# Distances on 32x32 blocks, products in spare tiles, and a new order of steps in a one-core kernel of four sublayers

### What does this kernel compute?

```python
# layer 0, experts: for every token, a sum over all 64 with weight 0 for those not chosen
expert_out = vmap(lambda g, u, d: (silu(x @ g.T) * (x @ u.T)) @ d.T)(Wg, Wu, Wd)
out = einsum('eth,te->th', expert_out, rw) + shared

# layer 1, attention: q and v from the normed x; the keys are the q of the last 64 positions
q = relu(einsum('btd,nde->btne', x, enc_q))          # 8 heads of 16
sig = q.mean(1) + 0.5 * q[:, ::8].mean(1)
metric = softplus(base + 0.1 * (gelu(sig @ w1 + b1) @ w2 + b2))
# distance of a query and a key: sum over e of metric * (q - k)^2, to the 64 positions of a window;
# the 32 smallest are weighted by 1 / sqrt(distance), the values summed with them,
# a Hebbian term added, heads gated by the length of the row, and decoded
```

### What was edited?

Distances go by pairs of heads: the queries are kept in one tile Qb for the whole batch, each 32 rows (two heads) times 32 columns (16 queries masked to the even head, 16 to the odd), written by two ScalarE copies a batch instead of eight masked products on VectorE and GpSimd. Each 128x128 matmul becomes four on 32x32 blocks.

```diff
-        rr = [sb(f"rr{i}", [128, T]) for i in range(2)]
-        Qb = [r[:, :].rearrange("p (a c) -> p a c", a=GT) for r in rr]
+        Qb = sb("Qb", [128, 2 * T])
+        rr = [Qb[:, T * i:T * i + T] for i in range(2)]
+        Qb4 = Qb[:, :].rearrange("p (a k t) -> p a k t", k=2, t=TQ)
         Ed = [sb(f"Ed{i}", [128, 2 * GT, WK]) for i in range(2)]
         Wk = [sb(f"Wk{i}", [128, GT, WK]) for i in range(2)]
...
                     mm(t[:, 0:GT * WK], La[:, g, :], flat(Ra[k]), True, False)
                     for i in range(GT):
                         w = slice(g * GT * TQ + TQ * i, g * GT * TQ + TQ * i + WK)
-                        p = mm(t[:, WK * i:WK * i + WK], Qb[k][:, i, :], mk2[:, w], False, i == GT - 1)
+                        for j in range(0, 128, 32):
+                            p = mm(t[j:j + 32, WK * i:WK * i + WK],
+                                   Qb[j:j + 32, 32 * (g * GT + i):32 * (g * GT + i) + 32], mk2[j:j + 32, w],
+                                   False, i == GT - 1)
                     p.then_inc(sems(full(bank("dist", b, g))), 1)
 
...
+            def operands(b):
+                for k, half in enumerate(("even", "odd")):
+                    yield
+                    sc_.wait_ge(empty(bank("enc", b)), nth("enc", b) + 1)
+                    if b == 0:
+                        sc_.wait_ge(full(bank("wp")), nth("wp") + 1)
+                    else:
+                        sc_.wait_ge(full(bank("dist", b - 1, NG - 1)), nth("dist", b - 1, NG - 1) + 1)
+                    act(Qb4[:, :, k, :], kp[:, PADK:].rearrange("p (a t) -> p a t", t=TQ), ACT.Copy,
+                        scale=K(half)).then_inc(sems("qb"), 1)
 
```

```diff
+        early = [mo, yTs[0], yTs[1], ksq, hf, hg, wT[0], wT[1], kp, mk2, Ed[1]]
+
+        def early_tile(t):
+            return (flat(t) if len(t.shape) == 3 else t)[:, 0:T]
+
+        tiles_of = [early_tile(t) for t in early] + [t[:, :] for t in S]
+
+        def product_tile(n):
+
+            return tiles_of[n] if n < len(tiles_of) else S[(n - len(early)) % RING][:, :]
+
+        def tile_free(n):
+
+            return n - RING + 1 if n >= len(tiles_of) else 0
+
+        def weighted_late(n):
+
+            return n < len(early)
+
+        def late_count(n):
+            return sum(weighted(m) and weight_on_vector(m) and weighted_late(m) for m in range(n + 1))
+
         def weighted(n):
             return n % NF >= NF - NR
...
                     t = filled("u", n)
-                    emptied(tt(s[:, :], s[:, :], t[:, :], ALU.mult), "u", n)
+                    emptied(tt(s, s, t[:, :], ALU.mult), "u", n)
 
             def weights():
                 for n in range(total):
                     if weighted(n) and weight_on_vector(n):
                         yield
-                        s, k = S[n % RING], (n % NF - (NF - NR)) // BLOCK
+                        s, k = product_tile(n), (n % NF - (NF - NR)) // BLOCK
                         dve.wait_ge(empty(bank("sp", n // NF, k)), nth("sp", n // NF, k) + 1)
-                        dve.wait_ge("silu", weight_count(n))
-                        if n >= RING:
-                            dve.wait_ge("down", n - RING + 1)
-                        emptied(tt(s[:, :], Rb[k][:, :], ps("g", n)[:, :], ALU.mult), "g", n)
+                        if weighted_late(n):
+                            dve.wait_ge(empty(bank("u", n)), nth("u", n) + 1)
+                            tt(s, s, Rb[k][:, :], ALU.mult).then_inc(sems("tw_v"), 1)
+                            continue
+                        dve.wait_ge("silu", weight_count(n) - late_count(n))
+                        if tile_free(n):
+                            dve.wait_ge("down", tile_free(n))
+                        emptied(tt(s, Rb[k][:, :], ps("g", n)[:, :], ALU.mult), "g", n)
 
             def after_adds(b):
```

```diff
-                dve.wait_ge(*own(tt(tmp, tmp, v, ALU.mult)))
+                if more:
+                    dve.wait_ge(*own(stt(tmp, v, more, tmp, ALU.add, ALU.mult)))
+                else:
+                    dve.wait_ge(*own(tt(tmp, tmp, v, ALU.mult)))
                 return own(stt(y, tmp, 1.5, y, ALU.add, ALU.mult))
...
-                sc_.wait_ge(*own(act(ln1[:, 2:3, :], ln1[:, 0:1, :], ACT.Ln)))
-                act(ln1[:, 2:3, :], ln1[:, 2:3, :], ACT.Exp, scale=-0.5).then_inc(sems("s_rs"), 1)
+                sc_.wait_ge("ld_c", 16)
+                sc_.wait_ge(*own(act(ln1[:, 2, :], mv1[:, :, 1], ACT.Ln, bias=K("eps5"))))
```

```diff
-                tt(PR[:, :], GWk[:, :], wqk[:, 1024:2048], ALU.mult).then_inc(sems("gwp"), 1)
+                for k in range(0, 1024, 256):
+                    p = tt(PR[:, k:k + 256], GWk[:, k:k + 256], wqk[:, 1024 + k:1280 + k], ALU.mult)
+                p.then_inc(sems("gwp"), 1)
```

ORDER is new for all engines. The queue's string, where `v` is a window load (or the store of the values ahead of a batch's eight loads) and `s` a store of the output:

```diff
-        "vvvvvvvvvvvvvvvvvvvvvvvvvvvvvsvsvvvvvsvssss",
+        "vvvvvvvvvvvvvvvvvvvvvvvvvvvvvvssvvvvsvvssss",
```

More of the change, by code:

```diff
@@ L48 @@
[L48 to L52, removed]
-    "dve":
[L54 to L61, removed]
@@ L62 @@
-    "act":
[L63 to L69, removed]
+        "yeyeyeeeeemaeaemaayeeeasssammsmmaeeeeeeemeeeeemeemmumeeameaeeeeemuaemmeueeeueymmyaeememyememeeemeeem"
@@ new lines @@
+        "memeeeeemeeeeemyemeeeeemmmeesmmeemmseemeeeeeeeemmmemseesemeeememeeeeeemmmeyehemyemeemmeeeeymeeeemmhe"
+        "mehhmeeeheemmeeehehmeeemememyeehhemmeaehamdeedmeadeemaemdeeadteeeaeemmamdtedemeemteeeetdemeteemmeeme"
+        "tmeetmeetememtemeeeemmeeaemeetateateeamtmmteseeemesmesemesteeememteemthyeeteeytmmmeeemeemyheehemetem"
+        "ememhehemhhemeeemeyehmhemeaeeeheeeademdmaeedeeaedammdaeeedaetetemmmmetemmdmeeeemeedmtmemeeaetetaeeee"
+        "ataetemmtmemeemeeeteemsteetmseeeeetmtseesmmemeemetmmeteetmeatmeeaeeheeeateaeemmameheeeehaetmamehhemm"
@@ new lines @@
+        "eemhehmemeemhmhmeeaheedmaeeeedeeaeeemdmemdmedaeeetmmmetdfmeeeeedteemmtmeemdeeeemeeetmeeteetemtmmtmee"
+        "eemtmemeetemteemetemeetemeeeemmeeteememmmtmthftftftfhfhhfhffhhfffhhhfdffdddfdftfdfdtdttffttffttfftft"
+        "tfftfttffttftttt",
+    "dve":
+        "yyycyyyyyyyyyeycyyyyyyyeayyyayyyyyyceeyyyyeaemyyamaaemeeaemeemuauumeeumeeumeuuauueumeeameyyyyyeyyyyy"
+        "ymeeyymeyyyeyymyyeemyeemeyyeyymeeyymeemeemeemeemeemeeeemehhhemehhyyemeyyeyyymeyeyyyyyhymyeyemyeyemyh"
+        "hyeyehmehemyhaehhhahemekkkkkkmekeakeakmkkkekekagmeekmkaegemkegaekkmkkkeegkmkkekemgeakemekkemegkkkeak"
+        "gkamkekkgemkyeekyeyegmekyyeghmeheghyyhymheeymeyyhyeyyyygymeyyyeymyyeyyhyhehhmehymeehaehmhaeemhekkkkk"
+        "akkemakeakkekkgkmeekmeakkemaekekakgkmegekmkekakgkekkmgeeakmekgemkekmeekgekmkkkgekemkkgeekegeamaeehhm"
+        "eghhhmaeeeagmheaeameahhehmheaehmhhhehemeemekkakkmekekkkeakgmekkemeekkkkkmkeekgmekmeekgekkgkmkeekgkkm"
+        "ekegkmkeekgkmekemkekgkemekemkeegkkghhhgghhhfhhhhhhhhhkkkkkkfkkkkkgkkkkgkkgkkkkkkkgkfgkkkkkkkkgkkkkgg"
+        "kkgkkgfggg",
@@ new lines @@
+    "act":
+        "yxxyxyeexexcexcxeayaexxysssasexeexexexexaexxexaexexexaueuxxeuuuyexeyxexexexeexxeexxeexxexyexexexyxes"
+        "xesexxeeexxexesexxeexxxexseemexyexxexhyeexxexxehexhhexoexeohxeexhxexehhyxeexhxhhkknkeennaxenkaxxnxkk"
+        "eengeenxxxakknnexxegeenxxexexxegexenngexexaxxeexeaexxeaxgxegesexxsesxexesxeymgexxeygxeyxheexxehxhexe"
+        "xoeoxhehxheehhxxexyehxexhhekexkxnkennkaknxxanknexkeneaegkxxxenenxgeenxxeaxeeaxexagnnxeegxxexexexeexg"
+        "xesxexesgxsxeexexegexsxgemxexxeahaxxeehexexhaooxhexehxheehhaehxexxhhkankkexeaexnexnkxenkexnkneexknxg"
+        "exfkxenengxexnexxexexexexgnxeegneexxxexgxeexgexexexxeeeegmgfhfhhhfhfhfohhhhohkfnnkfkknnknnkkfgnnnknn"
+        "ngfnnfgfngnffggffgg",
@@ L70 @@
     "pool":
[L71 to L74, removed]
+        "lylllllammaallaallalmlalmmlalllmlllmmllyylmllmllmlmlllmylllmlmllmllmllmllmlmllmlllmllyylmllllmlmllhm"
@@ L75 @@
+        "llmllmlylmhlmllmlllqlammllqlaamaallqmllpmallamlqlmqllmllpamlllmqlmlqllmplmllqlmlympllylmllhmlllmlyml"
+        "lhlmlmlllllaqlaammlaqmmallqalmallmalpqlmllqmllplmllmqllmllmlqlplmlqmlllmllpllammllaalaaahmallmhalmll"
+        "lmmllllqmllmlqlmmlqlllmlpllmqmllqmplllmlqlmllmlqplmlmmqphhqqqpqqpqqqp",
 }
@@ L78 @@
 for _n, _w in (("ident", 128), ("bd", 128), ("tri", 64), ("neglo", 1), ("ones", 128), ("heads", 2 * NH + GT * NEAR), ("pick", 128), ("negside", 1),
-               ("eps8", 1), ("even", 1), ("odd", 1), ("sel", 128), ("quarter", 4)):
+               ("eps8", 1), ("even", 1), ("odd", 1), ("sel", 128), ("quarter", 4), ("eps5", 1)):
     CONST[_n] = (_at, _w)
@@ L107, in constants @@
     put("odd", p[:, None] // HD % 2 == 1)
+    put("eps5", np.full((128, 1), 1e-5))
     put("eps8", np.full((128, 1), 1e-8))
@@ L377, in blocks_done @@
             return b * NF + NF - NR + BLOCK * k + BLOCK - 1
[L379 to L384, removed]
         def last_side(b, g):
@@ L538, in downs @@
                         pe.wait_ge("tw_p", weight_count(m))
+                    elif weighted(m) and weighted_late(m):
+                        pe.wait_ge("tw_v", late_count(m))
                     else:
```

(95 more changed lines are left out.)

16 lines of the change are left out of this document (3 added, 13 removed).

### What does the profiler show before the change?

One profiled execution on the slowest core, in us unless ns is written; L12 is line 12 of the kernel. 1 busy time (PEld: TensorE's weight loads), 2 busy tenths in 40 slices (PEclk: granted clock), 3 DMA queues, 4 the chain that ended last, 5 costly groups with the idle time before them and its releaser, 6 DMA issues.

```text
span 708.6 us, 12668 instructions
## 1 busy us (share of the span) xinstructions
PE 640.3 (90%) x3952; PEld 440.8 (62%) x3952; DVE 567.2 (80%) x2489; ACT 423.6 (60%) x773; POOL 385.5 (54%) x456
## 2 busy tenths in 40 slices
PE   2889999999999989999999899998999999987763
PEld 2546676667556755766567566665578656667652
DVE  3878876738876999897978998965659999838993
ACT  1645364646577858366569766447777664468721
POOL 2157367555555786646654875656645666424320
PEclk9989999999999999999999999999999999999977
DMA  8930000000010000000100000000100000010001
GB/s 300 396 88 0 1 1 0 1 1 0 1 33 3 4 16 20 10 12 1 26 10 1 10 12 19 18 3 1 26 10 7 12 16 16 10 40 29 20 23 45
DMA packets 25506, 22.06 MB, mean 31 GB/s; under 512 B 1860, under 2 KB 23376, under 8 KB 24928
## 3 DMA queue, kind: packets, MB, share of 16 engines
q1 hardware_dynamic: 25440, 21.26, 9.2%
HBM read 19.03 MB, written 2.23 MB: 30 GB/s over the span
## 4 chain that ended last, share of the span: by engine, by line
PE 60%; DVE 20%; ACT 8%; DMA 4%; issue 4%; SPq 2%; POOL 2%; DVEq 0%; POOLq 0%; ACTq 0%
PE bank_A L505 16%; PE bank_G L505 15%; PE bank_U L505 14%; PE bank_X L505 13%; DVE Wk L1233 4%; DVE S L802 4%; DMA vw<-vscratch 4%; DVE m L1230 3%; ACT Ed L1293 2%; SPq L411 2%; ACT PR L1293 1%; DVE GWk L802 1%; PE bank_X L514 1%; DVE xn L807 1%; PE bank_X L770 1%
## 5 line engine op out<-in xcount | busy, mean ns | idle before, releaser
L1571 POOL TENSOR_TENSOR Wlo<-Wgu,Whi 128x256 fp32r<-128x256 f32 x184 | 136.3, 749 | 112.9 <-ACT Whi L1293 111.7
L505 PE MATMUL bank_A<-S,WdT 128*128 128x512 f32 x368 | 184.3, 602 | 4.4 <-DVE S L802 3.5
L1571 POOL TENSOR_TENSOR S<-S,Rb 128x512 f32<-128x512 f32 x88 | 114.9, 1306 | 84.7 <-DVE S L802 84.4
L802 DVE TENSOR_TENSOR S<-S,bank_U 128x512 f32<-128x512 f32 x184 | 124.1, 682 | 34.5 <-PE bank_U L505 20.1
L1293 ACT ACTIVATE Whi<-Wgu 128x256 fp32r<-128x256 f32 x184 | 73.7, 414 | 63.8 <-PE bank_U L505 54.4
L505 PE MATMUL bank_G<-xH,Whi 128*128 128x512 f32 x184 | 96.8, 526 | 5.6 <-POOL Wlo L1571 1.9
L505 PE MATMUL bank_U<-xH,Whi 128*128 128x512 f32 x184 | 92.7, 504 | 3.9 <-DVE S L802 3.9
L505 PEld LDWEIGHTS bank_A<-S,WdT 128*128 128x128 f32 x368 | 65.8, 190 | 41.0 <-issue 22.3
L1293 ACT ACTIVATE S<-bank_G 128x512 f32<-128x512 f32 x96 | 57.1, 595 | 48.3 <-PE bank_G L505 45.6
L1233 DVE MATCH_REPLACE8 Wk<-m,Wk 128x79 f32<-128x79 f32 x384 | 82.0, 224 | 0.0
L1293 ACT ACTIVATE bank_G<-bank_G 128x512 f32<-128x512 f32 x88 | 51.3, 583 | 48.2 <-PE bank_G L505 47.9
(11 more groups left out here) (244 smaller groups left out, 1177.3 us busy)
## 6 DMA issues: line engine op xcount, KB each, us to landing
vw<-vscratch SPq DMA_DIRECT2D x32, 158.0 KB
Wgu<-in_Wgu SPq DMA_DIRECT2D x2, 2048.0 KB, 14.3
xs<-in_x SPq DMA_DIRECT2D x4, 256.0 KB, 6.0
wqk<-in_w_qkv SPq DMA_DIRECT2D x1, 1024.0 KB, 7.0
Wgu<-in_Wgu SPq DMA_DIRECT2D x1, 1024.0 KB, 9.1
vscratch<-mo SPq DMA_DIRECT2D x4, 256.0 KB
out<-xs SPq DMA_DIRECT2D x3, 256.0 KB, 9.7
Wgu<-in_Wgu SPq DMA_DIRECT2D x1, 512.0 KB, 4.9
```

Source lines behind the costliest of these rows:

```text
L505: return engine.matmul(dst, lhsT, rhs, start=start, stop=stop)
L802: return engine.tensor_tensor(dst, a, b, op)
L1571: return engine.tensor_tensor(dst, a, b, op)
```

### How long did it take before?

| what | value |
|---|---|
| median of 3 runs | 710.48 us (708.63 to 711.05) |
| profiled execution, its time / its span | 710.37 us / 708.6 us |
| TensorE busy | 640.3 us, 90% |
| VectorE / ScalarE / GpSimd busy | 567.2 / 423.6 / 385.5 us |
| 20 to 40 us: TensorE / VectorE busy, granted clock | 15.01 / 17.87 us, 0.95 |
| 40 to 60 us: TensorE busy, granted clock | 17.57 us, 0.88 |
| 240 to 280 us: TensorE / VectorE busy | 36.94 / 38.62 us |
| 440 to 480 us: TensorE / VectorE busy | 40.00 / 32.77 us |
| 560 to 600 us: TensorE / VectorE busy | 39.01 / 38.92 us |
| 660 to 680 us: TensorE / VectorE busy | 10.32 / 19.79 us |
| 680 to 709 us: TensorE / VectorE busy, granted clock | 14.22 / 17.45 us, 0.74 |
| chain that ended last | TensorE 60%, VectorE 20%, ScalarE 8%, DMA 4% |

### Did it help?

Change in run time: -2.7%.

The changed kernel takes 691.41 us (median of 4 runs, 690.54 to 691.71) against 710.45 us for the kernel before in the same session. The ratio is 0.9734, 95% interval [0.9714, 0.9754]: 19.0 us less. The forecast was 693 us.

The account below looks back on a forecast made before the run. The prediction took TensorE to bound the kernel up to about 600 us. It summed 11.5 us for distances, 3 for the start and 3 for the end to 17.5 us: 710.5 - 17.5 = 693 us, range 684 to 702.

Parts of the forecast that it names:

- the distances: Distance matmuls as 32 overlapping 32x32 pieces: 0.48 us less per group, 24 groups in the bound part, 11.5 us.
- the start: Kernel start: TensorE waits 2.13 us for a product, then runs at half clock; counted as 3 us gained.
- the end: Kernel end: third batch's store moves ahead in the queue; 3 us gained, the shorter metric chain included.
- the relief of VectorE and GpSimd: Masked queries leave VectorE (11.2 us) and GpSimd (22.4 us); in crowded stretches VectorE would otherwise keep part of TensorE's gain.
- the products in spare tiles: At the start, eleven experts can run ahead of the routing weights; part of the 3 us counted there.
- TensorE's run at half clock: At the start, TensorE runs at half clock after waiting 2.13 us for a product; part of the 3 us there.
- The store of the third batch: At the end, its 7.14 us ahead of the last window load would move two places forward; within the 3 us.
- The prediction's own doubt: At the end, the moved store will now delay the load before, so only 3 us were counted.
- The metric's place: Shorter metric chain, counted at the kernel's end within its 3 us, with no size of its own.
- the last 109 us: Final stretch of the kernel, in which TensorE was said to wait more than it works.
- The strongest way to the other side: 32x32 distance pieces don't overlap: 2.1 us a group, 26 us lost against 6 gained, 731 us; slower given 0.05.

### Why the time was forecast rightly and the reason for it was wrong

The time fell by 19.0 us to 691.41 us, and 693 us had been forecast, within the range of 684 to 702 us. That the number came out was luck. The prediction added up 11.5 us for the distances, 3 us for the start and 3 us for the end. Measured were 1.4 to 1.7 us at most for the distances, 5.5 us for the start, mostly from another source, and nothing for the end; the new order of the steps, which the prediction gave no term in the middle of the kernel, made up the rest.

**The main cause is the new order of the steps on the engines.** The changed kernel with the old orders, the metric's steps in their old place included, took 707.5 us: 16.1 us more than the changed kernel's 691.41 us, and only 2.3 us less than the kernel before that it was timed against (709.77 us). Every engine works through a fixed list, and an item whose input is late holds up all that stands behind it. In the middle of the kernel, between the starts of expert tiles 20 and 183 (of 184, numbered from 0), TensorE waited 13.7 us before, 12.5 us with the old orders in the changed kernel and 3.6 us after; before, 5.3 us of these waits were for expert products of VectorE, after it 0.8 us. This part got shorter by 13.2 us in all, and took 11.6 us longer again with the old orders. The Trainium skill, "PSUM — Partial Sum Buffer", section "Engine vs sequencer instructions", says that the queues of ScalarE, VectorE and GpSimd are strictly first in, first out. The traces agree: with the old orders ScalarE's logarithm of the first norm stood behind weight splits that waited for a load until 7.95 us, though its input was there at about 5.9 us. Of the 16.1 us, about 3 us belong to the metric's steps ahead of the row lengths: with those two exchanged alone under the new order the kernel took 694.55 us, 3.1 us more. The old and new lists were compared as wholes only, and only by taking the new ones out of the changed kernel. Which engine's list is worth how much stays open, and so does what the new order would give in the kernel before, without the relief of VectorE and GpSimd and the spare tiles.

**The distances on 32x32 blocks were counted as 11.5 us and are worth 1.4 to 1.7 us at most.** The blocks alone in the kernel before gave 1.7 us (708.3 against 710.04 us), and taking them back out of the changed kernel cost 1.4 us (692.83 us); the first is barely clear of the scatter of the runs, the second is not. The step that failed read the rows' durations: 1.01 us for a group of eight full-array pieces, against eight times 66 ns, the time in which 79 columns were taken to stream (430 ns for 512 columns of plain float32 in the profile), so 0.48 us less in each of 24 groups. That the blocks overlap was right: 32 pieces hold TensorE for 0.68 us, where one after the other they would need 2.1 us by that estimate. But a pipelined row ends long after the next may start. From the first start to the next work the eight full-array pieces held TensorE for 0.85 us, not 1.01, and the 32 blocks hold it for 0.68 us, not 0.53; and the blocks begin 0.34 us behind the matmul ahead of them, where the full-array pieces begin 0.24 us behind it (medians of 24 groups). That leaves 0.07 us a group. The Trainium skill, "TensorEngine Tiling (Array Packing)", section "Key Properties", says that changing the tiling mode drains TensorE; the 0.10 us lost at the entry agree with that in kind, though no run here separates it from the weight loads. "TensorE: Matmul & The Clock Gate" of the Trainium skill, "Measured speedup vs the span model", adds some 4 ns to the duration of one matmul for each further tile of a pack; worked out as an estimate for four tiles at 66 ns it gives 78 ns a window's pass, 0.62 us a group, near the 0.68 us of the trace.

**The relief of VectorE and GpSimd was taken to be what lets the gain through.** Under the old order it is worth little: with blocks and with ScalarE masking the queries, the kernel before took 707.33 us against 708.3 us with the blocks alone, although VectorE had 10 us less to do in the middle (420.77 against 430.58 us). So it was not the amount of VectorE's work that held TensorE in the kernel before. That it was the place of the products in VectorE's list is a reading of the waits (5.3 of 13.7 us for such products before, 0.8 us after); no run moved the products alone.

**The start was counted as 3 us for the products in spare tiles and gave 5.5 us, from another source.** Putting the four VectorE steps that make `sel` back ahead of the first norm, where they wait for the constants, cost 3.9 us (695.28 us). In its trace 2.4 us of this come from the later start; the other 1.6 us go with a stretch at half clock (80 to 84 us, granted clock 0.57) that may or may not have to do with it. With the old orders in the changed kernel, spare tiles and all, 0.7 us of the 5.5 us were left at expert 20 (94.6 against 95.3 us). What the spare tiles are worth under the new order was not measured. The prediction named them and TensorE's run at half clock, and that run stayed: the granted clock between 30 and 40 us and between 40 and 50 us was 0.90 and 0.76 before, 0.76 and 0.90 after. It did not look at the 11.8 us that TensorE waited for the first norm, the longest wait of the whole trace, of which 7.9 us are left.

**The end was counted as 3 us and gave none.** From the last expert's start to the end it takes 102.4 us before and after. The store of the third batch moved ahead by one load, not by two places. The prediction's own doubt was right, that the store would only delay another load: the last load is waited for 6.39 in place of 7.13 us, an earlier one 3.86 us. The metric's place, lumped in with the end, does count, but in the middle: with the row lengths back ahead of it the kernel took 3.1 us more (694.55 us), and TensorE waited 2.2 us more between experts 20 and 183. The prediction also said that TensorE waits more than it works in the last 109 us; before, it was busy for 76.2 us of them.

**The strongest way to the other side** was that blocks would not overlap and cost 2.1 us a group. They overlap: a group holds TensorE for 0.68 us.

### What carries over to other kernels?

Price a matmul group from its first start to the start of what follows, with the handover from what stands ahead, and never from the duration of the row: here that is 0.07 us a group in place of the 0.26 us between the durations. Where engines run through fixed lists and the busiest is busy 97% of the time, as TensorE was between 80 and 600 us (504.86 of 520 us), the few per cent that are left are waits of some hundred nanoseconds spread over the lists; lightening another engine (10 us here) brought about 1 us, a new order of the same steps 16 us. Before a difference of 1 or 2 us between two traces is given to an edit, see where the granted clock was low in each: a stretch at half clock was worth 1.6 us here. In the first microseconds look at each list for an item that waits for a later load than the critical one: here a step behind the constants on one engine and two splits ahead of a logarithm on another held up the first norm.

### What did the runs show of the hardware that was not expected?

- The 32 pieces on 32x32 blocks start 21 ns apart (0.68 us for 32), while 32 pieces on 79x32 with 32 columns take 0.39 us from first start to the next work (248.39 to 248.78 us), 12 ns apart. So the blocks start more slowly than pieces can start, and more slowly than the 17 ns that streaming alone would give (an estimate: 66 ns for 79 columns, shared by four). What sets the 21 ns stays open.
- From the side matmul's start to that of the distances it took 0.24 to 0.25 us with full-array pieces (two kernels) and 0.32 to 0.34 us with blocks (six kernels), as medians of 24 groups each.
- One stretch at half clock (80 to 84 us, granted clock 0.57) put all work behind it back by 1.6 us: with the `sel` steps ahead of the first norm, expert 16 starts 2.4 us later than in the changed kernel and expert 18 4.0 us later. TensorE was busy for 18.43 of the 20 us between 60 and 80 us in both kernels, and the clock fell in one of them only.
- Two waits can hide one another: with `sel` behind the norm TensorE's first work starts at 7.93 us in place of 10.67 us in the new order. In the old one, with ScalarE's logarithm behind the weight splits, it starts at 11.79 us, as it had before.
